# Source roots kept as rows, and the gathers of edge sums accumulating onto them

**Profiler page.** The page is one execution under the profiler, slowest core; times in us unless marked ns, Lnnn a source line. Parts: engine busy times, 40 slices in busy tenths (PEclk is TensorE's granted clock), DMA queues, the critical chain, the costliest instruction groups (busy, mean ns, idle before and its releaser), DMA issues.

```text
span 1082.8 us, 23379 instructions
## 1 busy us (share of the span) xinstructions
PE 911.6 (84%) x5835; PEld 654.3 (60%) x5835; DVE 926.3 (86%) x3438; ACT 780.5 (72%) x2114; POOL 808.8 (75%) x792
## 2 busy tenths in 40 slices
PE   4789989999989989989799999999878788788840
PEld 2555555655656556656476666776667677677740
DVE  6888888888888888888889999999889998999960
ACT  3688888878888888887678888888754554555550
POOL 7777777777777777777377777777766777777775
PEclk9899999999999999998999999999989999999985
DMA  7478878878878878776556677667867666777620
GB/s 203 136 209 247 236 207 238 236 202 239 235 209 247 231 227 235 232 228 195 174 173 208 212 217 218 208 206 212 251 210 218 200 193 201 201 210 205 202 84 24
DMA packets 118262, 222.57 MB, mean 206 GB/s; under 512 B 25988, under 2 KB 46667, under 8 KB 118130
## 3 DMA queue, kind: packets, MB, share of 16 engines
q1 hardware_dynamic: 93042, 184.37, 56.7%
q0 software_dynamic: 25088, 36.72, 13.1%
HBM read 135.85 MB, written 87.00 MB: 206 GB/s over the span
## 4 chain that ended last, share of the span: by engine, by line
DVE 37%; PE 23%; issue 16%; ACT 13%; DMA 8%; POOL 2%; SPq 1%; DVEq 1%; ACTq 0%; POOLq 0%
DVE C L861 6%; PE p_c L522 6%; DVE ST L877 6%; ACT YN L713 5%; PE p_h L494 5%; DVE Y L869 4%; DMA XA<-agg_src 4%; DVE H L853 4%; ACT junk_a L704 4%; PE p_msg L551 4%; DVE SC L925 4%; DMA HD<-z_dst 3%; DVE MV L885 3%; PE p_x L502 2%; PE p_dst L562 2%
## 5 line engine op out<-in xcount | busy, mean ns | idle before, releaser
L713 ACT ACTIVATE YN<-Y,NM,RS 128x96 f32<-128x96 f32 x686 | 265.2, 459 | 17.8 <-DVE NM L894 17.8
L432 POOL DMA_INDIRECT XG<-table,aggi x196 | 208.4, 1063 | 77.4 <-issue 70.4
L432 POOL DMA_INDIRECT XG<-in_xrows,srci x196 | 201.6, 1028 | 61.1 <-issue 55.8
L472 POOL DMA_INDIRECT out_rows<-YE,outi x196 | 197.3, 1006 | 66.1 <-issue 55.7
L432 POOL DMA_INDIRECT YE<-in_xrows,dsti x196 | 200.5, 1023 | 59.7 <-issue 59.7
L522 PE MATMUL p_c<-wr,H 128*128 128x96 f32 x880 | 126.0, 288 | 51.4 <-DVE C L861 51.3
L494 PE MATMUL p_h<-XT,wr 128*96 128x512 f32 x306 | 159.7, 604 | 1.0 <-issue 1.0
L877 DVE BATCH_NORM_STATS2 ST<-Y 128x6 f32<-128x96 f32 x784 | 145.1, 248 | 13.8 <-DVE Y L869 0.5
L522 PEld LDWEIGHTS p_c<-wr,H 128*128 128x128 f32 x880 | 110.3, 197 | 76.3 <-DVE C L861 73.6
L925 DVE TENSOR_TENSOR_SCAN SC<-RUN,SC,p_msg 96x512 f32<-96x512 f32 x96 | 121.7, 1267 | 2.3 <-PE p_msg L551 1.5
L853 DVE SCALAR_TENSOR_TENSOR H<-H 96x512 f32<-96x512 f32 x153 | 101.6, 664 | 0.0
(11 more groups left out here) (142 smaller groups left out, 2133.5 us busy)
## 6 DMA issues: line engine op xcount, KB each, us to landing
XT<-in_xcols SPq DMA_DIRECT2D x98, 384.0 KB
out_rows<-YN SPq DMA_DIRECT2D x98, 384.0 KB
RUN<-same_run SPq DMA_DIRECT2D x98, 192.0 KB
SB<-in_src_flat SPq DMA_DIRECT2D x49, 256.0 KB
root_src<-RT SPq DMA_DIRECT2D x49, 192.0 KB, 4.6
table<-ROW SPq DMA_DIRECT2D x49, 192.0 KB
z_dst<-HD SPq DMA_DIRECT2D x49, 192.0 KB
agg_src<-XG SPq DMA_DIRECT2D x49, 192.0 KB, 4.1
```

The source lines that it names most:

```text
L432: pool.indirect_dma_start(out=to, out_offset=None, in_=rows, in_offset=bass.IndirectOffsetOnAxis(ap=idx, axis=0), bounds_check=bound, oob_ ...
L472: pool.indirect_dma_start(out=out, out_offset=bass.IndirectOffsetOnAxis(ap=outi[:, t:t + 1], axis=0), in_=YE[:, t, :], in_offset=None, bou ...
L713: last = act.activation(YN[:, c % NYN, r, :], Y[:, c % NY, r, :], ACT.Identity, bias=NM[:, c % NLN, r:r + 1], scale=RS[:, c % NLN, r:r + 1])
```

**Old kernel.**

| | before |
|---|---|
| median of 3 runs | 1085.72 us |
| profiled execution: time, span | 1084.56, 1082.8 us |
| granted TensorE clock, mean | 0.965 |
| busy PE / VectorE / ScalarE / GpSimd | 84 / 86 / 72 / 75 % |
| VectorE busy, 850 to 900 us | 46.33 of 50 us |
| GpSimd busy, 850 to 900 us | 38.46 of 50 us |
| gathers into `XG` from the table, first and last start | 539.7, 809.5 us |
| scatters from 800 to 1040 us: count, busy, idle as issue, idle on ScalarE | 170, 171.5, 48.4, 9.8 us |
| `agg_src` stores, first and last issue; issue to landing, median | 560.4, 835.8; 4.1 us |
| `RT` eviction on ScalarE (96x512) / C eviction (128x384) | 679 / 479 ns |

**Reference program.**

```python
def conv(x, src, dst, edge_attr, W_msg, W_edge, W_root, b):
    msg = x[src] @ W_msg + edge_attr @ W_edge
    agg = segment_max(msg, dst, num_segments=N)      # 0 where no edge arrives
    return agg + x @ W_root + b
c1 = leaky_relu(conv(x, ..., W1...)); c2 = leaky_relu(conv(c1, ..., W2...))
out = layernorm(x + c2)
```

**Patch.** The root of a source is computed with rows and columns swapped, without its bias, and stored as 128 rows of 4 x 96. In the third part SyncE loads a group's root rows into its `XG` buffer, GpSimd's gathers add the table rows onto them (no bounds check now), and the total goes through `agg_src`, `XA` and the turning as before. ScalarE evicts it with the bias; VectorE's add, and the load of `RT`, are gone.

```diff
-        root_src = nc.dram_tensor("root_src", [G, D, GE], F32).ap()
+        root_src = nc.dram_tensor("root_src", [G, P, Q * D], F32).ap()
-        RT = sb("RT", [D, 2, GE])
+        RT = sb("RT", [P, 2, Q, D])
-        root_in = sems("root_in", 2)
+        root_in = sems("root_in", NXG)
             def load_root(g):
-                for par in (0, 1):
-                    sp.wait_ge(root_out[par], 16 * ((G + 1 - par) // 2))
-                if g >= 2:
-                    sp.wait_ge(agg_sum, g - 1)
-                sp.dma_start(RT[:, g % 2, :], root_src[g:g + 1, :, :].rearrange("g d e -> d (g e)"))\
-                  .then_inc(root_in[g % 2], 16)
+                m = G + g
+                sp.wait_ge(root_out[g % 2], 16 * count_in(2, g))
+                if m - NXG < G:
+                    sp.wait_ge(src_turned, m - NXG + 1)
+                else:
+                    sp.wait_ge(*agg_stored(g - NXG))
+                sp.dma_start(XG[:, m % NXG, :, :].rearrange("p q f -> p (q f)"),
+                             root_src[g:g + 1, :, :].rearrange("g p f -> p (g f)")).then_inc(root_in[g % NXG], 16)
 ...
                 if 0 <= i - NA - 2 < G:
                     store_agg(i - NA - 2)
+                if i == NA:
+                    for g in range(3):
+                        load_root(g)
+                if 0 <= i - NA + 2 < G and i > NA:
+                    load_root(i - NA + 2)
 ...
                     load_agg(t)
-                    load_root(t)
 ...   (GpSimd)
                 m = G + g
-                pool.wait_ge(*gathered(m - NXG))
-                if m - NXG < G:
-                    pool.wait_ge(src_turned, m - NXG + 1)
-                else:
-                    pool.wait_ge(*agg_stored(g - NXG))
+                pool.wait_ge(root_in[g % NXG], 16 * count_in(NXG, g))
                 for t in range(g * Q, g * Q + Q):
-                    gather(XG[:, m % NXG, t % Q, :], table1, aggi[:, t:t + 1], EP + NZ - 1, xg_in[m % NXG])
+                    pool.indirect_dma_start(
+                        out=XG[:, m % NXG, t % Q, :], out_offset=None, in_=table1,
+                        in_offset=bass.IndirectOffsetOnAxis(ap=aggi[:, t:t + 1], axis=0),
+                        compute_op=ALU.add).then_inc(xg_in[m % NXG], 16)
 ...   (TensorE)
             def root_of_sources(g):
                 pe.wait_ge(xs_ready, g + 1)
-                pe.matmul(p_src[0:D, :], wr1[0:D, :], XS[0:D, g % 2, :], start=True, stop=True).then_inc(root_mm, 1)
+                for q in range(Q):
+                    last = pe.matmul(p_src[:, q * D:(q + 1) * D], XS[0:D, g % 2, q * P:(q + 1) * P], wr1[0:D, :],
+                                     start=True, stop=True)
+                last.then_inc(root_mm, 1)
 ...   (ScalarE)
-                act.activation(RT[:, g % 2, :], p_src[0:D, :], ACT.Identity, bias=b1c[:]).then_inc(root_act, 1)
+                act.activation(RT[:, g % 2, :, :], rows4(p_src), ACT.Copy).then_inc(root_act, 1)
+            def sums(g):
+                act.wait_ge(agg_turned, g + 1)
+                act.wait_ge(msg_mm, G + g - 1)
+                act.wait_ge(root_mm, G)
+                act.activation(XS[0:D, (G + g) % 2, :], p_look[0:D, :], ACT.Identity, bias=b1c[:]).then_inc(agg_sum, 1)
 ...
                 if edges:
                     rows(e)
+                if 0 <= u + 1 < G:
+                    sums(u + 1)
                 if 0 <= u - 2 < G:
                     c2e(u - 2)
 ...   (VectorE)
-            def add_agg(g):
-                e = G + g
-                dve.wait_ge(agg_turned, g + 1)
-                dve.wait_ge(root_in[g % 2], 16 * count_in(2, g))
-                dve.wait_ge(msg_mm, e - 1)
-                dve.wait_ge(root_mm, G)
-                dve.tensor_tensor(XS[0:D, e % 2, :], p_look[0:D, :], RT[:, g % 2, :], ALU.add).then_inc(agg_sum, 1)
 ...
-                if 0 <= u + 1 < G:
-                    add_agg(u + 1)
```

More of the change, by code:

```diff
@@ L334, in store_root @@
                 sp.wait_ge(root_act, g + 1)
-                sp.dma_start(root_src[g:g + 1, :, :].rearrange("g d e -> d (g e)"),
-                             RT[:, g % 2, :]).then_inc(root_out[g % 2], 16)
+                sp.dma_start(root_src[g:g + 1, :, :].rearrange("g p f -> p (g f)"),
+                             RT[:, g % 2, :, :].rearrange("p q f -> p (q f)")).then_inc(root_out[g % 2], 16)
             def store_z1(g):
```

**Forecast.** In the last stage GpSimd's issue of indirect transfers was taken as the tighter bound than VectorE. Last stage about +1 us, first stage +2 us and longer landing 1 us summed to +4 us, 1089.5 us, range 1080 to 1104.

**After the run.** The edit cost 9.0% of the run time.

| | before | after |
|---|---|---|
| median | 1085.52 us | 1182.23 us |
| ratio, 95% interval | | 1.0898 [1.0866, 1.093] |
| profiled execution: time, span | 1084.56, 1082.8 us | 1183.71, 1181.8 us |
| GpSimd: first gather of sums starts | 539.65 | 546.14 |
| GpSimd: last gather of sums ends | 810.53 | 912.64 |

What follows compares the result with a forecast made beforehand.

Steps and rivals of the forecast that it cites:

- the step that failed: Middle stage, gathers of sums: no row prices an accumulating gather, so the plain one's 1.3 us, with 1 us for longer landing.
- its upper tail: Middle stage: an accumulating transfer costs GpSimd or the DMA engines more, where gathers take 5.2 us a group and steps 5.8.
- The root load in front of each group: Last group's gathers wait for a root load issued near 813.5, so the first scatter starts near 823, 8 us later.
- The add taken off VectorE: Last stage: at most about 7 us of waiting on computed rows can go, though 33 us of adds leave VectorE.
- The turned product in the first stage: First stage: four short matmuls for one cost 0 to 10 us over 49 groups, mostly hidden behind GpSimd; taken as +2 us.
- The terms of the forecast, +1, +2 and +1 us: Last stage net about +1 us, turned root product +2 us, longer landing of accumulating gathers 1 us; sum given as +4 us.

**Why the prediction was wrong.**

The prediction was 1089.5 us with a range to 1104; the measured 1182.23 us lies far above.

**The main cause, and the step that failed.** The change made GpSimd's 196 gathers of sums accumulating ones. The prediction found no row for such a gather and took the plain one's 1.3 us from issue to issue, with 1 us in all for a longer landing. That step failed: the accumulating form takes 1.54 us and the usual 0.30 us gap, 1.84 us. For 196 gathers that are issued back to back this is 0.54 x 196 = 106 us more work for GpSimd; the stretch of gathers grew by 95.6 us, from 270.9 to 366.5, as some 10 us of waits and longer instructions of before went under. Put alone into the kernel before, the form made it 1175.47 us instead of 1085.25; taken alone out of the changed kernel, it left 1093.5 of 1182.23. In the middle stage, where the sums are gathered beside dense chunks, the prediction had seen how little room there was: four gathers, one group, every 5.2 us beside a step of 5.8 us, in which SyncE issues one dense chunk's transfers. Four accumulating ones take 7.4 us, and now they set the pace of the steps: from 600 to 700 us SyncE issued 14 dense loads instead of 17. An unpriced operation on an engine with so little room should have opened the range, as an extra 0.5 us for each of 196 is 100 us. That the accumulating transfer might cost GpSimd more stood in the prediction as its upper tail, and was given only some 14 us.

The page "DMA: Bandwidth & Descriptors" of the Trainium skill, in its section "SWDGE vs HWDGE vs iDMA", says that accumulation during a DMA is to be had only from GpSimd's path, where software on GpSimd builds the descriptors, the orders to the DMA engines. This agrees with the time lying in GpSimd's instruction: halving the bytes left it at 1540 ns, halving the rows took it to 1412. The same page's section "Anatomy of one DMA — SWDGE (gpsimd) path", SWDGE being GpSimd's software path, calls the time of descriptor generation small, and says that many can be emitted before the cost shows. Here the part that goes with the rows is small for one gather, 128 ns for 64 rows, but it shows at once where gathers follow each other without a wait: with half the rows in all 196 the kernel took 1162.59 us instead of 1182.23.

**The root load in front of each group.** The changed kernel loads a group's root rows into the ring before its gathers. It was said that SyncE issues the last group's load late, so the scatters start near 823 us instead of 814.68. With plain gathers and the root loads in place the load was issued at 813.53 us, where 813.5 had been forecast, and the first scatter started at 823.96: this step was right in mechanism and size. Without the loads the scatters started at 810.77, so the delay that they cause there is 13.2 us. The same loads also hold the first gather, whose indices had been ready for 14 us, until 548.27 us; this was not foreseen. With plain gathers the loads cost 11.4 us in all (1093.5 against 1082.07 us without them). In the changed kernel itself the far end was hidden, as the slow gathers came later than any load.

**The add taken off VectorE.** It was said that at most about 7 us of waits on computed rows could come back, since GpSimd needs 1.29 us a scatter. As an upper bound this held: with 33 us of adds gone from VectorE the stretch of scatters did not get shorter (259.3 before, 260.0 after). But the sum took all 7 us back; that term was mis-sized, and nothing was gained. Of the 259.3 us, 196 x 0.98 and 196 x 0.30 are 250.9, and busy time above that, in single scatters of 1.1 to 1.5 us, took 197.3 - 192.1 = 5.2; only about 3 us were waits. After, the waits are nearly gone and that excess is 200.6 - 192.1 = 8.5 us. The excess is not the add's doing: with the source roots turned and the add kept on VectorE the scatters are busy 199.9 us too. (The terms of the forecast, +1, +2 and +1 us, give 1089.7 on 1085.7, not 1089.5; nothing hangs on it.)

**The turned product in the first stage.** The source's root product with rows and columns swapped, four short matmuls for one, was given +2 us, as a cost on TensorE mostly hidden behind GpSimd. The sign was wrong: alone in the kernel before it gave 1079.68 us instead of 1086.09, ratio 0.9942 [0.9924, 0.9961]. The first stage did not end with GpSimd but with the computing engines: in the kernel before GpSimd's last first-stage gather ended at 524.7 us, and GpSimd then stood 14.9 us, until the last write of the indices, which started at 538.3. With the turned product that write started at 532.8, and GpSimd, whose last gather ended at 532.5, stood 1.6 us. The two rows, before and with the turned product:

```profile
539.65 0.99 POOL L432 DMA_INDIRECT XG<-table,aggi  x1 [14.92 <-issue]
```

```profile
534.16 0.99 POOL L433 DMA_INDIRECT XG<-table,aggi  x1 [1.62 <-issue]
```

Whether the four short matmuls, ScalarE's shorter eviction (482 ns instead of 679) or the roots' new layout in DRAM bring this was not separated.

**What to carry to other kernels.**

First find the engine whose instructions follow each other with only the issue gap between them; in the last stage here it was GpSimd at 77% "busy", and VectorE's 93% was the looser bound: taking the add off VectorE left the stretch of scatters as long as it was. An operation that moves work into that engine's instructions must be priced before all else, by one run of the kernel with that form alone: adding in the gather saved VectorE 0.67 us a group and cost GpSimd 4 x 0.54 = 2.2 us. A load that a ring now needs ahead of each use is better issued as early as its buffer is free than at a fixed step of an in-order queue: at its fixed step it held the first gather 14 us here. No kernel with earlier loads was run.

**What was not expected of the hardware.**

- An indirect gather of 128 rows of 384 bytes takes GpSimd 0.94 us without a bounds check, 1.00 with it and 1.54 when it accumulates (without a check); 1.54 also with 192 bytes a row, and 1.41 with 64 rows.
- It makes 32 packets when plain and 144 when accumulating, 80 with 64 rows: without the add rows share packets, with it each has its own (144 also with 192 bytes a row).
- GpSimd's first-stage gathers got longer on average where the source roots were turned, at an unchanged median of 997 ns: 205.0 + 204.0 us busy for 392 after, against 201.6 + 200.5 before. With the accumulating form alone they kept 200.3 + 200.4; with the turned product alone they took 205.3 + 204.4. What lengthens single ones to 1.2 to 1.5 us stays open.
